# Six local-attention layers on one core: output product, query transposes and head normalisation reordered inside an attention item

### What does this kernel compute?

```python
def attn_layer(x, Wqkv, qs, ksc, Wo):
    b, n, _ = x.shape
    q, k, v = jnp.split(x @ Wqkv, 3, -1)
    q, k, v = (sh(q), sh(k), sh(v))              # heads apart
    q, k = l2norm(q) * qs, l2norm(k) * ksc
    q = q * cos * scale + rotate_half(q) * sin * scale
    k = k * cos * inv + rotate_half(k) * sin * inv
    out = local_attention(q, k, v)               # softmax over the own and the previous window
    return out.transpose(0, 2, 1, 3).reshape(b, n, INNER) @ Wo
...
for layer in range(6):                           # shift_tokens and the residuals around both
    x = attn_layer(...) + x
    x = ffn_layer(...) + x
```

### Which lines change?

On TensorE, an item's order `values` half 0, `turn` half 1, `output` half 0, `values` half 1, `turn_q`, `output` half 1 becomes `values` half 0, `output` half 0, `turn` half 1, `turn_q`, `values` half 1, `output` half 1. On ScalarE, the square of the following keys goes behind the first copy of transposed probabilities, the copy of the second half of the values goes ahead of the second copy, and the copy of the turned queries goes ahead of the keys' norm seeds. On VectorE, the keys' cosine product goes ahead of their sum of squares, and the heads are inverted and normalised in three pieces (7, 7 and 2 heads, one for each PSUM bank), the first of which waits for the first value product alone. On GpSimd, the keys' rotated parts are added ahead of the refinement of their norms.

```diff
--- before.py
+++ after.py
@@ -1342,10 +1342,10 @@
                         pool.wait_ge(seeded[0][seq], this)
                         refine_norms(0, seq, norms_before)
                         scale_by_norms(0, seq, this, norms)
+                        if seq or adds_first_keys:
+                            add_rotated(1, seq, this)
                         pool.wait_ge(seeded[1][seq], this)
                         refine_norms(1, seq, norms_before)
-                        if seq or adds_first_keys:
-                            add_rotated(1, seq, this)
                         scale_by_norms(1, seq, this, norms)
 
                 rotate_tile(0, layer_tiles, adds_first_keys=False)
@@ -1396,8 +1396,8 @@
 
         @block.vector
         def _(dve):
-            start_counts(dve, xT_split, summed, cos_done, top_ready, lowered, oT_split, den_inverted,
-                         o_normed, attn_added, moments_ready, xn_ready, xnT_split, floored_sums)
+            start_counts(dve, den_inverted, counts=2)
+            start_counts(dve, xT_split, summed, cos_done, top_ready, lowered, oT_split, o_normed, attn_added, moments_ready, xn_ready, xnT_split, floored_sums)
             start_counts(dve, gated, counts=2)
             start_counts(dve, hidden_split)
             for seq in range(SEQS):
@@ -1458,21 +1458,34 @@
             def values_out(item, last):
 
                 seq = item.seq
-                most = pairs[1][:, :, 0:SLOTS * (HD + 1)].rearrange("p b (h d) -> p b h d", d=HD + 1)
-                rest = pairs[2][:, 0, 0:(HEADS - 2 * SLOTS) * (HD + 1)].rearrange("p (h d) -> p h d", d=HD + 1)
+
+                def slots(bank):
+                    first, end = bank * SLOTS, min((bank + 1) * SLOTS, HEADS)
+                    slot = pairs[1 + bank // 2][:, bank % 2, 0:(end - first) * (HD + 1)]
+                    return slot.rearrange("p (h d) -> p h d", d=HD + 1), slice(first, end), end - first
+
+                def invert(bank):
+                    values, heads, _ = slots(bank)
+                    return dve.reciprocal(rden[:, heads].rearrange("p (h o) -> p h o", o=1), values[:, :, HD:HD + 1])
+
+                def normalise_heads(bank):
+                    values, heads, count = slots(bank)
+                    return dve.tensor_tensor(values_sum[:, heads], values[:, :, 0:HD],
+                                             rden[:, heads].rearrange("p (h o) -> p h o", o=1)
+                                             .to_broadcast([P, count, HD]), ALU.mult)
+
+
                 dve.wait_ge(o_ready[0][seq], item.this)
+                invert(0).then_inc(den_inverted[seq], 1)
+                dve.wait_ge(den_inverted[seq], item.before * 2 + 1)
+                dve.wait_ge(oT_ready[1 - seq], last)
+                normalise_heads(0)
                 dve.wait_ge(o_ready[1][seq], item.this)
-                dve.reciprocal(rden[:, 0:2 * SLOTS].rearrange("p (b h o) -> p b h o", b=2, o=1), most[:, :, :, HD:HD + 1])
-                dve.reciprocal(rden[:, 2 * SLOTS:HEADS].rearrange("p (h o) -> p h o", o=1), rest[:, :, HD:HD + 1])\
-                    .then_inc(den_inverted[seq], 1)
-                dve.wait_ge(den_inverted[seq], item.this)
-                dve.wait_ge(oT_ready[1 - seq], last)
-                dve.tensor_tensor(values_sum[:, 0:2 * SLOTS].rearrange("p (b h) d -> p b h d", b=2), most[:, :, :, 0:HD],
-                                  rden[:, 0:2 * SLOTS].rearrange("p (b h o) -> p b h o", b=2, o=1)
-                                  .to_broadcast([P, 2, SLOTS, HD]), ALU.mult)
-                dve.tensor_tensor(values_sum[:, 2 * SLOTS:HEADS], rest[:, :, 0:HD],
-                                  rden[:, 2 * SLOTS:HEADS].rearrange("p (h o) -> p h o", o=1)
-                                  .to_broadcast([P, HEADS - 2 * SLOTS, HD]), ALU.mult).then_inc(o_normed[seq], 1)
+                invert(1)
+                invert(2).then_inc(den_inverted[seq], 1)
+                dve.wait_ge(den_inverted[seq], item.this * 2)
+                normalise_heads(1)
+                normalise_heads(2).then_inc(o_normed[seq], 1)
 
             def split_xT(item):
                 seq = item.seq
@@ -1558,8 +1571,8 @@
                     lower_scores(item, 1, last)
                     if following:
                         times_sin(1, following, item)
+                        times_cos(1, following, item)
                         sum_squares(1, following)
-                        times_cos(1, following, item)
                     if not following:
                         second_tile = (layer_tiles + 1)
                         statistics(second_tile, (layer_tiles + 2))
@@ -1788,18 +1801,20 @@
                         keep_past(item)
                     if following:
                         seed_norms(0, following)
+                    copy_probsT(item, 0, last)
+                    if following:
                         square(1, following, item)
-                    copy_probsT(item, 0, last)
                     exponentials(item, 1)
+                    if following:
+                        copy_values(1, following)
                     copy_probsT(item, 1, last)
                     if not following:
                         keep_past(item)
                         act.wait_ge(w1_lo_done, split_pieces)
                         act.activation(w2_hi_cols[:, :], w2_cols, ACT.Copy).then_inc(w2_hi_done, 1)
                     if following:
-                        copy_values(1, following)
+                        copy_qT(following, item)
                         seed_norms(1, following)
-                        copy_qT(following, item)
                     act.wait_ge(oT_ready[seq], this)
                     if previous:
                         act.wait_ge(y_ready[previous.seq], previous.this)
@@ -2046,8 +2061,6 @@
                     pe.wait_ge(v_mixed[seq], item.before * DMA)
                     pe.wait_ge(probsT_copied[0][seq], this)
                     values(item, 0).then_inc(o_ready[0][seq], 1)
-                    pe.wait_ge(probs_ready[1][seq], this)
-                    turn(2, probs[:, 1].rearrange("p i n -> p (i n)"), probsT_ready[1][seq])
                     if previous:
                         if second:
                             pe.wait_ge(xT_split[second.seq], second.this)
@@ -2055,11 +2068,13 @@
                             pe.wait_ge(attn_added[seq], item.before)
                         pe.wait_ge(wo_lo_done, layer + 1)
                         output(previous, 0, 2)
-                    pe.wait_ge(probsT_copied[1][seq], this)
-                    values(item, 1).then_inc(o_ready[1][seq], 1)
+                    pe.wait_ge(probs_ready[1][seq], this)
+                    turn(2, probs[:, 1].rearrange("p i n -> p (i n)"), probsT_ready[1][seq])
                     if following:
                         pe.wait_ge(cos_done[1][following.seq], following.this)
                         turn_q(following)
+                    pe.wait_ge(probsT_copied[1][seq], this)
+                    values(item, 1).then_inc(o_ready[1][seq], 1)
                     if previous:
                         output(previous, 1, 2)
                     pe.wait_ge(o_normed[seq], this)
```

### What does the profiler show before the change?

The page is one execution under the profiler, slowest core; times in us unless marked ns, Lnnn a source line. Parts: engine busy times, 40 slices in busy tenths (PEclk is TensorE's granted clock), DMA queues, the critical chain, the costliest instruction groups (busy, mean ns, idle before and its releaser), DMA issues.

```text
span 3180.8 us, 76739 instructions
## 1 busy us (share of the span) xinstructions
PE 2997.2 (94%) x31026; PEld 2619.2 (82%) x31034; DVE 2216.4 (70%) x3496; ACT 1726.3 (54%) x2719; POOL 1311.4 (41%) x1665
## 2 busy tenths in 40 slices
PE   7867969999999999999999999999999999999999
PEld 6646858888988888988888988879888889888889
DVE  6685757776577776677775677775777766777765
ACT  4565545555555555555555555555555555555554
POOL 1022344444344544254443345453345443444440
PEclk9998989999999999999999999999999999999999
DMA  3100010001110002110002200012100011100011
GB/s 135 40 2 6 16 52 21 21 18 54 54 48 20 19 21 64 42 50 20 19 20 75 61 21 21 19 40 62 54 20 18 22 53 54 49 20 18 22 35 51
DMA packets 84409, 115.78 MB, mean 36 GB/s; under 512 B 12876, under 2 KB 70746, under 8 KB 80730
## 3 DMA queue, kind: packets, MB, share of 16 engines
q1 hardware_dynamic: 71130, 67.98, 7.1%
q10 hardware_dynamic: 12928, 42.91, 5.2%
HBM read 55.93 MB, written 4.19 MB: 19 GB/s over the span
## 4 chain that ended last, share of the span: by engine, by line
PE 54%; DVE 16%; issue 6%; ACT 5%; POOL 3%; SPq 1%; DMA 1%; DVEq 0%; ACTq 0%; POOLq 0%
PE pair L1896 11%; DVE top L1452 7%; PE pair L2001 4%; DVE probs L1455 3%; DVE sums L1441 3%; PE pair L2003 3%; PE pair L2002 3%; PE pair L1953 3%; ACT probs L1710 3%; PE pair L1880 3%; PE pair L1882 3%; PE pair L1881 3%; PE pair L1937 3%; PE small L1902 3%; PE small L1904 3%
## 5 line engine op out<-in xcount | busy, mean ns | idle before, releaser
L1308 POOL TENSOR_TENSOR rot<-rot,sin_part 128x1024 f32<-128x1024 f32 x186 | 443.4, 2384 | 505.8 <-DVE rot L1426 505.8
L1710 ACT ACTIVATE probs<-probs 128x1024 f32<-128x1024 f32 x192 | 203.3, 1059 | 320.2 <-DVE probs L1455 320.2
L1315 POOL TENSOR_TENSOR rot<-rot,inverse 128x1024 f32<-128x1024 f32 x192 | 365.9, 1906 | 21.3 <-POOL rot L1308 0.4
L2001 PE MATMUL pair<-x_hi,w_hi 128*114 128x256 f32 (+1 forms) x1152 | 330.7, 287 | 6.7 <-DVE x_lo L1575 6.7
L2003 PE MATMUL pair<-x_hi,w_lo 128*114 128x256 f32 (+1 forms) x1152 | 325.3, 282 | 0.0
L2002 PE MATMUL pair<-x_lo,w_hi 128*114 128x256 f32 (+1 forms) x1152 | 324.3, 281 | 0.0
L1880 PE MATMUL pair<-wqkv_hi,x_hi 128*128 128x512 f32 x720 | 300.1, 417 | 2.4 <-DVE x_lo L1482 2.4
L1882 PE MATMUL pair<-wqkv_hi,x_lo 128*128 128x512 f32 x720 | 283.6, 394 | 0.0
L1881 PE MATMUL pair<-wqkv_lo,x_hi 128*128 128x512 f32 x720 | 281.6, 391 | 0.0
L1661 ACT ACTIVATE work<-pair 128x1024 f32<-128x1024 f32 x186 | 189.3, 1018 | 165.7 <-PE pair L1882 165.4
L1452 DVE TENSOR_REDUCE top<-pair 128x8 f32<-128x1024 f32 x192 | 234.2, 1220 | 54.7 <-PE pair L1938 54.7
(11 more groups left out here) (264 smaller groups left out, 9097.3 us busy)
## 6 DMA issues: line engine op xcount, KB each, us to landing
V<-V ACTq DMA_DIRECT2D x96, 260.0 KB, 2.9
probs<-in_attn_w SPq DMA_DIRECT2D x30, 512.0 KB, 3.6
fw<-in_ffn_w ACTq DMA_DIRECT2D x6, 2140.0 KB, 9.2
xs<-stream SPq DMA_DIRECT2D x192, 64.0 KB
xs<-stream SPq DMA_DIRECT2D x192, 63.5 KB
attn_rest<-in_attn_w SPq DMA_DIRECT2D x6, 1152.0 KB, 5.5
layer_tables<-in_rope SPq DMA_DIRECT2D x6, 1024.0 KB, 5.7
bit_raw<-in_bit_w SPq DMA_DIRECT2D x3, 1024.0 KB, 7.1
```

Source lines behind the costliest of these rows:

```text
L1308: pool.tensor_tensor(rot[i][:], rot[i][:], sin_part[i][:], ALU.add).then_inc(rotated[i][seq], 1)
L1315: pool.tensor_tensor(rot[i][:], rot[i][:], inv.to_broadcast([P, HEADS, HD]), ALU.mult)\
L2001: mm(out, w1_hi[:, c, at:at + n], x_hi[:, c, :, :], start=(c == 0), stop=False)
```

### How fast was the old version?

| what | value |
|---|---|
| time, median of 3 runs | 3179.65 us (3178.33 to 3179.93) |
| the profiled execution's own time | 3182.73 us |
| its span | 3180.8 us, 76739 instructions |
| TensorE matmul (PE) busy | 2997.2 us, 94% |
| TensorE weight load (PEld) busy | 2619.2 us, 82% |
| VectorE (DVE) busy | 2216.4 us, 70% |
| ScalarE (ACT) busy | 1726.3 us, 54% |
| GpSimd (POOL) busy | 1311.4 us, 41% |
| mean granted TensorE clock | 0.987 |

### What was predicted before the run?

The prediction took TensorE to bound an attention item, so only its waits count: -59.5 + 51 gives -8 us at most, about -2 us expected since shape switching stays. Predicted 3178 us, range 3160 to 3197.

### Faster or slower?

New time over old: 1.0039, so close to no change.

The changed kernel takes 3192.62 us (median of 5 runs, 3190.70 to 3193.22) against 3179.83 us before: ratio 1.0039, 95% interval 1.0027 to 1.0051. It is slower by 12.8 us.

What follows compares the result with a forecast made beforehand.

Steps and rivals of the forecast that it cites:

- Removed waits: TensorE, before first value product (probabilities' copy, 23.1 us) and second transpose (exponentials, 36.4 us): up to 59.5 us removed.
- The new wait for the second copy: TensorE before the second value product: 2.27 us needed, two transposes fill 1.70 us; 0.57 us an item, 51 us added.
- The sum of the two: Whole kernel: -59.5 + 51 = -8 us at most; about -2 us expected, as part of the old waits is shape switching.
- I take that as even: VectorE's tail, shortened by normalisation by banks, against the lost cover of the queries' transpose: taken as even.
- The strongest slower case: ScalarE's square finishing about 1.6 us later delays cosine product and queries' transpose, 0.2 us an item: about 3196 us.

### Why the forecast of no change was wrong

**The main cause.** The forecast was 3178 us, 2 us less than before. The changed kernel is 12.8 us slower than before (3192.62 against 3179.83) because VectorE's floor under the keys' sums of squares, a maximum of 16 numbers a partition, is held until GpSimd's addition of the rotated keys ends. It takes 1.31 us instead of 0.17. The change brought the two together: it puts the addition right behind the cosine product on GpSimd, and the cosine product ahead of the sums on VectorE. The head normalisation, which follows on VectorE, starts late, and TensorE waits for it ahead of the transpose of the heads. With the floor at its place but reading one operand from SBUF instead of two, it took 0.19 us beside the running addition, and the kernel 3169.29 us, 0.30% faster than before (interval 0.19% to 0.40%). Without the hold the change gains about 10 us (the kernel before took 3178.98 us beside those runs); the hold costs about 22, the sum of that gain and the 12.8 us lost.

The Trainium skill has this in "SBUF — State Buffer", section "Who interferes with whom": a VectorE instruction with two SBUF inputs contends with a GpSimd instruction that reads SBUF, one with at most one such input does not (outside the modes in which VectorE uses both its ports for one input), and whichever comes second is blocked until the first ends. The traces agree: 1.31 us with two inputs, ending 0.03 us behind the addition; 0.19 us with one. The head normalisation, which reads one operand from PSUM and one from SBUF, took 0.62 us beside the addition in that run and 0.62 us without it.

**Removed waits, forecast up to 59.5 us: right in kind, too high in size.** The forecast took the wait for the exponentials (36.4 us over the whole execution) as 0.39 us in each item. In the trace of before 84 items paid about 0.25 us each, 21.4 us in all; the other 15.0 us lay in the last item of each layer. In the changed kernel the second to fifteenth items no longer wait for the exponentials. The 21.4 us that are left lie in the last item of each layer (17.57) and the first (3.87). The matmuls' wait for the first copy of transposed probabilities, 23.1 us, is gone.

**The new wait for the second copy, forecast 0.57 us in 90 items (51 us): right in kind, somewhat high.** The second value product now waits for the copy of the second half of the transposed probabilities. That measured 0.48 us in 84 items, 40.3 us.

**The sum of the two, forecast -8 us at most and -2 expected: the number is luck.** With the floor reading one operand from SBUF, so without the hold, the kernel measured -9.7 us. By the distance from one item's heads to the next, in the profiled executions, the 72 ordinary items (third to fourteenth of a layer) got only 0.05 us shorter each, 3.6 us in all. Another 5.5 us came at the end of the layers: the fifteenth item is 0.34 us longer and the last 1.26 us shorter. The forecast counted nothing for the last item, and why it is shorter stays open.

**"I take that as even": the step that failed.** The prediction set the shorter tail of VectorE (the heads normalised in three pieces) against the cover lost by moving the queries' transpose, and put the balance at zero, by the length of the pieces. It asked how long the pieces are and not when VectorE could start them, nor what GpSimd would be doing then. In its place stand the 22 us of the hold. Without the hold the step would have been nearly right: VectorE then waits for TensorE (0.72 us in an ordinary item), and only the six first items wait for the heads, 8.0 us in all against 5.9 before. With the hold each of the 72 ordinary items takes 0.13 us more (21.21 against 21.08 us). The first item of a layer, which has no output product to cover the tail, takes 0.84 us more; TensorE waits there for the heads for 2.2 us, against 1.3 without the hold and 0.98 before.

The second item of a layer takes 0.9 us more on average, but 1.7 us in three layers and 0.1 in the others. The trace shows what sets these three apart: the granted clock of TensorE stands at 0.50 there (1.2 instead of 2.4 GHz) for 3.4 us, from 463.8, 1381.9 and 2300.1 us on, about 1 us after TensorE had taken up work again behind the 2.2 us wait of the first item. In the other three layers the same wait was followed by no such stretch (granted clock 1.00), and why stays open. The profiled executions of before and of the kernel without the hold have three such stretches too, but in the last item of three layers, so these 1.7 us are not simply a price of the hold.

**The strongest slower case, 3196 us, was near the time for a wrong reason.** It had the square of the keys, which ScalarE finishes later, delay the cosine product and so the queries' transpose. In the trace of an ordinary item the queries' transpose follows the transpose of the second half of the probabilities without a wait. That the time came within 4 us of it is luck.

**What the two bounds do together.** The wait for the second copy and the held maximum both bound the transpose of the heads. Removing the copy's wait alone, by moving a quarter of an output product between the two transposes, gave nothing (3194.14 us): TensorE then waited 0.42 us for the normalised heads. Removing the hold alone, by leaving the floor out, gave 3170.60, and both gave 3147.48, 1.05% faster than before (interval 0.90% to 1.20%).

The trace of before held the sign already. VectorE's split of `x_lo`, which reads two SBUF operands in the same shape each time, has two lengths there, in the view of the tile (count, then nanoseconds minimum/median/maximum):

```profile
L1575 DVE TENSOR_TENSOR x_lo<-probs,x_hi x42: 691/692/694, 793.4 to 3161.8; 128x512 fp32r<-128x512 f32 x42
L1575 DVE TENSOR_TENSOR x_lo<-work,x_hi x6: 2443/2446/2493, 768.7 to 3056.7; 128x512 fp32r<-128x512 f32 x6
```

In all six layers the slow one began about 0.2 us behind the start of one of GpSimd's subtractions of weights, which takes 2.1 us, and ended 0.55 us behind its end.

### What carries over to other kernels?

When a change moves work on VectorE or GpSimd, list which instructions of the two will now run side by side, and check each VectorE instruction with two SBUF operands: however small, it may end only behind GpSimd's. Such a hold shows as a longer busy time and not as a wait, so look for one line and shape with two durations. And when a stretch has two late inputs, removing the earlier one gives nothing; test both together before a theory is dropped.

### What was not expected of the hardware?

A VectorE instruction of 16 elements a partition, 0.17 us by itself, took up to 1.33 us beside a GpSimd addition of 1024 elements. GpSimd itself paid nothing: its addition took 2.36 us there and 2.39 us before. The profile counts the held time as VectorE's work: of the 121.5 us by which VectorE seemed busier, 28.8 are left in the kernel whose floor reads one SBUF operand (2245.2 against 2216.4 us).
